# Feed-forward stage of a post-norm transformer layer: another order on GpSimd and ScalarE, and an inner dimension padded from 704 to 768

**Profiler page.** The page is one execution under the profiler, slowest core; times in us unless marked ns, Lnnn a source line. Parts: engine busy times, 40 slices in busy tenths (PEclk is TensorE's granted clock), DMA queues, the critical chain, the costliest instruction groups (busy, mean ns, idle before and its releaser), DMA issues. The chain is left out here.

```text
span 3766.0 us, 117960 instructions
## 1 busy us (share of the span) xinstructions
PE 3603.0 (96%) x44716; PEld 1849.0 (49%) x44716; DVE 3171.6 (84%) x3808; ACT 2655.1 (71%) x4945; POOL 576.6 (15%) x843
## 2 busy tenths in 40 slices
PE   9979999999998999999999999998999998999998
PEld 5514444444444444444354444444444435777776
DVE  7879898979897988898888979897989947888887
ACT  5628787878787878787787878787878883333433
POOL 0000000000000000000000000000000005777776
PEclk9969999999999999999999999999999998999999
DMA  7740202020202020111202020202020001111110
GB/s 207 188 69 5 40 5 39 6 40 5 39 5 40 5 40 15 30 27 19 39 5 39 5 40 5 39 5 40 5 39 7 5 5 48 42 39 40 42 40 24
DMA packets 103720, 129.59 MB, mean 34 GB/s; under 512 B 42604, under 2 KB 95492, under 8 KB 100252
## 3 DMA queue, kind: packets, MB, share of 16 engines
q1 hardware_dynamic: 103334, 123.41, 16.3%
HBM read 80.91 MB, written 41.94 MB: 33 GB/s over the span
## 5 line engine op out<-in xcount | busy, mean ns | idle before, releaser
L722 DVE TENSOR_REDUCE slot_max<-max_bank 128x1 f32<-128x1024 f32 x2048 | 2419.2, 1220 | 387.0 <-PE max_bank L545 382.6
L711 ACT ACTIVATE probs<-ring 128x512 f32<-128x512 f32 x4096 | 2238.3, 599 | 552.9 <-PE ring L545 502.0
L545 PE MATMUL ring<-q_stack,k_stack 104*32 104x512 bf16 x16384 | 1518.7, 383 | 69.4 <-issue 62.9
L545 PE MATMUL max_bank<-k_stack,q_stack 102*32 102x512 bf16 x16384 | 1321.1, 386 | 28.9 <-DMA k_stack<-k_parts 20.5
L576 PE MATMUL pv_bank<-probs,v_step 128*32 128x512 f32 x8192 | 1097.7, 598 | 26.4 <-issue 26.2
L545 PEld LDWEIGHTS ring<-q_stack,k_stack 104*32 104x32 bf16 x16384 | 500.3, 95 | 714.9 <-ACT probs L711 277.2
L545 PEld LDWEIGHTS max_bank<-k_stack,q_stack 102*32 102x32 bf16 x16384 | 503.8, 97 | 658.2 <-issue 284.2
L528 POOL TENSOR_TENSOR v_step<-ones 128x64 f32<-128x64 f32 x64 | 19.6, 305 | 2760.8 <-PE pv_bank L576 2760.7
L576 PEld LDWEIGHTS pv_bank<-probs,v_step 128*32 128x32 f32 x8192 | 279.1, 111 | 199.7 <-issue 34.6
L943 PE MATMUL gu_bank<-gate_up_T,xqT 128*128 128x352 f32 x1024 | 328.4, 464 | 1.6 <-ACT xqT L1035 1.5
L943 PEld LDWEIGHTS gu_bank<-gate_up_T,xqT 128*128 128x128 f32 x1024 | 185.4, 190 | 97.5 <-ACT xqT L1035 12.9
(11 more groups left out here) (100 smaller groups left out, 2020.2 us busy)
## 6 DMA issues: line engine op xcount, KB each, us to landing
k_stack<-k_parts SPq DMA_DIRECT2D x96, 256.0 KB
q_parts<-parts_q SPq DMA_DIRECT2D x64, 192.0 KB, 2.9
k_parts<-parts_k SPq DMA_DIRECT2D x64, 192.0 KB, 3.1
q_stack<-q_parts SPq DMA_DIRECT2D x15, 768.0 KB
xT<-in_xT SPq DMA_DIRECT2D x16, 512.0 KB, 3.8
context<-ctxn SPq DMA_DIRECT2D x64, 128.0 KB, 2.0
ctx_in<-context SPq DMA_DIRECT2D x64, 128.0 KB, 2.1
x_in<-in_x SPq DMA_DIRECT2D x64, 128.0 KB, 2.1
```

What stands on the lines that cost most here:

```text
L545: mm = nc.tensor.matmul(out[32 * s:32 * s + 32, cols:cols + QC], lhs[0:rows, at + 32 * s:at + 32 * s + 32], rhs[0:rows, rhs_at:rhs_at + QC ...
L711: nc.scalar.activation(probs[:, t % (2 * HG), :], ring[RING_AT["score", t] % 3][:], ACT.Exp).then_inc(exped, 1)
L722: nc.vector.tensor_reduce(smax[:, n:n + 1], mbank[n % 2][:], axis=AX.X, op=ALU.max).then_inc(mslot, 1)
```

**Old kernel.**

| what | value |
| --- | --- |
| time, median of 3 runs | 3763.78 us (3762.6 to 3766.06) |
| profiled execution | 3767.81 us, span 3766.0 us |
| last stage, 3150 to 3225 us: busy us of 75 | PE 75.00, PEld 52.88, DVE 65.56, ACT 29.27, POOL 58.41 |
| granted clock in that stretch | 1.00 |
| `out_tile` on ACT (L1066) | 600 ns, waits for `nbias` 162.5 us over 55 tiles |
| `x` on DVE (L1104) | 413 ns, waits for `rstd` 35.4 us over 54 tiles |
| second copies of `hqT` on ACT (L1051, L1052) | 363 ns and 260 ns |
| root of the first norm on POOL (L888, L890) | 0.19 us and 0.55 us, at 3407.86 and 3408.12 us |
| first norm's aggregate on DVE (L1089) | 3406.64 to 3406.82 us |

**Task.**

```python
# x: 8192 tokens x 256; w_gate, w_up: 704 x 256; w_down: 256 x 704; BLOCK = 16
def fp4_quant_dequant(x):
    xb = x.reshape(shape[:-1] + (shape[-1] // BLOCK, BLOCK))
    scale = jnp.max(jnp.abs(xb), axis=-1, keepdims=True) / 6.0
    scale = jnp.maximum(scale, jnp.float32(1e-12))
    xn = xb / scale
    idx = jnp.searchsorted(_MID, jnp.abs(xn))
    q = _GRID[idx] * jnp.sign(xn) * scale
    return q.reshape(shape)

def fp4_linear(x, w):
    return jnp.einsum('bsk,nk->bsn', fp4_quant_dequant(x), fp4_quant_dequant(w))

x = _layernorm(x + attention(x))
h = _silu(fp4_linear(x, w_gate)) * fp4_linear(x, w_up)
x = _layernorm(x + fp4_linear(h, w_down))
```

**Change tried.** GpSimd multiplies hq of a tile one iteration later, behind the next tile's reciprocal root. For that `h_small` and `h_scale` get two buffers. ScalarE writes the output tile one iteration later, behind the copy of `cT`. `hq` and the down weights get 64 more columns and rows of zeros, so that all six blocks have 128 rows, and the two copies of the last blocks of `hqT` become one.

```diff
--- before.py
+++ after.py
@@ -96,11 +96,11 @@
         self.nc.vector.tensor_reduce(self.amax, self.blocks(self.x), axis=mybir.AxisListType.X, op=mybir.AluOpType.max,
                                      apply_absolute_value=True).then_inc(self.done[0], 1)
 
-    def block_scale(self, used):
+    def block_scale(self, used, buffers=1):
 
         self.dve.wait_ge(self.done[0], self.n + 1)
         if used is not None:
-            self.dve.wait_ge(used, self.n)
+            self.dve.wait_ge(used, self.n + 1 - buffers)
         self.nc.vector.tensor_scalar(self.scale, self.amax, UP / 6.0, UP * 1e-12, mybir.AluOpType.mult,
                                      mybir.AluOpType.max).then_inc(self.done[1], 1)
 
@@ -174,6 +174,7 @@
         q_sems = [sem(f"wquant{i}") for i in range(7)]
         w_enlarged = sem("w_enlarged")
         w_done, wt_done, wt_evac = sem("w_done"), sem("wt_done"), sem("wt_evac")
+        pad_set = sem("down_pad_set")
         STORES = 16 * 4
         dst = {"q": scratch["q"], "k": scratch["k"]}
 
@@ -244,6 +245,11 @@
                 for n in "qk":
                     for j in range(2):
                         sp.wait_ge(stored[n][j], STORES * (CHUNKS // 2))
+
+            @block.gpsimd
+            def _(pool):
+                nc.gpsimd.memset(keep["down"][F % P:P, F // P, :], 0.0).then_inc(pad_set, 1)
+                pool.wait_ge(pad_set, 1)
 
             @block.tensor
             def _(pe):
@@ -801,10 +807,12 @@
         rstd = [sb(f"rstd{i}", [P, 1]) for i in range(2)]
 
         small1, big1, c1 = (sb(n, [P, E]) for n in ("x_small", "x_big", "x_c"))
-        small2, big2, c2 = (sb(n, [P, F]) for n in ("h_small", "h_big", "h_c"))
+        small2 = [sb(f"h_small{i}", [P, F]) for i in range(2)]
+        big2, c2 = (sb(n, [P, F]) for n in ("h_big", "h_c"))
         am1, sc1, rs1 = (sb(n, [P, NB1]) for n in ("x_amax", "x_scale", "x_inverse"))
-        am2, sc2, rs2 = (sb(n, [P, NB2]) for n in ("h_amax", "h_scale", "h_inverse"))
-        xq, hq = sb("xq", [P, E]), sb("hq", [P, F])
+        sc2 = [sb(f"h_scale{i}", [P, NB2]) for i in range(2)]
+        am2, rs2 = (sb(n, [P, NB2]) for n in ("h_amax", "h_inverse"))
+        xq, hq = sb("xq", [P, E]), sb("hq", [P, HT * P])
         sg, h = sb("silu_gate", [P, 2, F // 2]), sb("h", [P, F])
         G = ps("gu_bank", [P, 4, 512])
         HB, TB, OB, DB = ps("h_bank", [P, 512]), ps("t_bank", [P, 512]), ps("o_bank", [P, 512]), ps("d_bank", [P, 512])
@@ -829,7 +837,7 @@
             with eng.Fori(2, TILES // 4 - 1) as v:
                 for j in range(4):
                     body(v, j)
-            for i in range(TILES - 4, TILES + 4):
+            for i in range(TILES - 4, TILES + 5):
                 body(i // 4, i % 4)
 
         def tile(v, j, off):
@@ -859,7 +867,7 @@
                     load((n, 0, n))
 
                 def body(v, j):
-                    here, ahead, done = tile(v, j, 0), tile(v, j, 4), tile(v, j, -4)
+                    here, ahead, done = tile(v, j, 0), tile(v, j, 4), tile(v, j, -5)
                     if here and ahead:
                         sp.wait_ge(s["c_tr"], here[0] + 1)
                         sp.wait_ge(s["xb_done"], here[0] + 1)
@@ -879,8 +887,9 @@
                 nc.gpsimd.memset(eps[:], EPS).then_inc(mset, 1)
                 nc.gpsimd.memset(mone[:], -1.0).then_inc(mset, 1)
                 nc.gpsimd.memset(tie[:], FP4_TIE).then_inc(mset, 1)
+                nc.gpsimd.memset(hq[:, F:HT * P], 0.0).then_inc(mset, 1)
                 pool.wait_ge(const["bo"], 16)
-                pool.wait_ge(mset, 4)
+                pool.wait_ge(mset, 5)
 
                 def rsqrt(i, n):
 
@@ -896,6 +905,11 @@
                 def body(v, j):
                     if t := tile(v, j, 0):
                         rsqrt(0, t[0])
+                    if t := tile(v, j, -3):
+                        pool.wait_ge(s_q2[6], t[0] + 1)
+                        if positive(t[0]):
+                            pool.wait_ge(s["hb_tr"], t[0])
+                        scale(hq[:, 0:F], small2[t[2] % 2], sc2[t[2] % 2], NB2).then_inc(s["hq_done"], 1)
                     if t := tile(v, j, -2):
 
                         n = t[0]
@@ -904,7 +918,7 @@
                         pool.wait_ge(s["rs2_tie"], n + 1)
                         if positive(n):
                             pool.wait_ge(s_q2[4], n)
-                        scale(small2, h, rs2t, NB2).then_inc(s_q2[3], 1)
+                        scale(small2[t[2] % 2], h, rs2t, NB2).then_inc(s_q2[3], 1)
                     if t := tile(v, j, 1):
                         n, v2, j2 = t
                         pool.wait_ge(in_loaded[j2], 32 * (v2 + 1))
@@ -925,11 +939,6 @@
                         nc.gpsimd.tensor_tensor(nmean[:], mv[1][:, 0:1], mone[:], ALU.mult).then_inc(s["nmean2"], 1)
                         pool.wait_ge(s["nmean2"], n + 1)
                         nc.gpsimd.tensor_tensor(nbias[:], nmean[:], rstd[1][:], ALU.mult).then_inc(s["nbias2"], 1)
-                    if t := tile(v, j, -2):
-                        pool.wait_ge(s_q2[6], t[0] + 1)
-                        if positive(t[0]):
-                            pool.wait_ge(s["hb_tr"], t[0])
-                        scale(hq, small2, sc2, NB2).then_inc(s["hq_done"], 1)
 
                 over_tiles(pool, body)
 
@@ -997,8 +1006,7 @@
                         if positive(n):
                             pe.wait_ge(s["hb_done"], n)
                         for k in range(3, HT):
-                            w = min(P, F - k * P)
-                            mm = nc.tensor.transpose(TB[0:w, (k - 3) * P:(k - 2) * P], hq[:, k * P:k * P + w], ident[:])
+                            mm = nc.tensor.transpose(TB[:, (k - 3) * P:(k - 2) * P], hq[:, k * P:(k + 1) * P], ident[:])
                         mm.then_inc(s["hb_tr"], 1)
                     if t := tile(v, j, -1):
                         n = t[0]
@@ -1012,8 +1020,7 @@
                         if positive(n):
                             pe.wait_ge(s["z1"], n)
                         for k in range(HT):
-                            w = min(P, F - k * P)
-                            mm = nc.tensor.matmul(DB[:, 0:E], hqT[0:w, k * P:(k + 1) * P], keep["down"][0:w, k, :],
+                            mm = nc.tensor.matmul(DB[:, 0:E], hqT[:, k * P:(k + 1) * P], keep["down"][:, k, :],
                                                   start=k == 0, stop=k == HT - 1)
                         mm.then_inc(s["down"], 1)
 
@@ -1038,6 +1045,13 @@
                         if positive(t[0]):
                             act.wait_ge(s["wo_mm"], t[0])
                         nc.scalar.copy(cT[:], HB[:, 0:2 * P]).then_inc(s["cT_done"], 1)
+                    if t := tile(v, j, -5):
+                        n, v2, j2 = t
+                        act.wait_ge(s["nbias2"], n + 1)
+                        if positive(2 * v2 + j2 // 2):
+                            act.wait_ge(out_stored[j2 % 2], 16 * (2 * v2 + j2 // 2))
+                        nc.scalar.activation(ot[:, j2 % 2, :], z[:, j2 % 2, :], ACT.Identity, bias=nbias[:],
+                                             scale=rstd[1][:]).then_inc(s["out_done"], 1)
                     if t := tile(v, j, -3):
                         if positive(t[0]):
                             act.wait_ge(s["down"], t[0])
@@ -1048,25 +1062,14 @@
                     if t := tile(v, j, -3):
                         act.wait_ge(s["hb_tr"], t[0] + 1)
 
-                        nc.scalar.copy(hqT[:, 3 * P:5 * P], TB[:, 0:2 * P]).then_inc(s["hb_half"], 1)
-                        nc.scalar.copy(hqT[0:64, 5 * P:6 * P], TB[0:64, 2 * P:3 * P]).then_inc(s["hb_done"], 1)
+                        nc.scalar.copy(hqT[:, 3 * P:HT * P], TB[:, 0:3 * P]).then_inc(s["hb_done"], 1)
                     if t := tile(v, j, -2):
-                        enlarge(c2, small2, s_q2, t[0])
+                        enlarge(c2, small2[t[2] % 2], s_q2, t[0])
                     if t := tile(v, j, -1):
                         act.wait_ge(s["gate"], t[0] + 1)
                         if positive(t[0]):
                             act.wait_ge(s["h_done"], t[0])
                         nc.scalar.activation(sg[:], G[:, 0:2, 0:F // 2], ACT.Silu).then_inc(s["silu"], 1)
-                    if t := tile(v, j, -4):
-
-                        n, v2, j2 = t
-                        act.wait_ge(s["nbias2"], n + 1)
-                        if positive(2 * v2 + j2 // 2):
-                            act.wait_ge(out_stored[j2 % 2], 16 * (2 * v2 + j2 // 2))
-                        nc.scalar.activation(ot[:, j2 % 2, :], z[:, j2 % 2, :], ACT.Identity, bias=nbias[:],
-                                             scale=rstd[1][:]).then_inc(s["out_done"], 1)
-
-                s["hb_half"] = sem("f_hb_half")
                 over_tiles(act, body)
 
             @block.vector
@@ -1081,7 +1084,7 @@
                         dve.wait_ge(s["st1"], n + 1)
                     if gate:
```

(4 more changed lines are left out.)

**Estimate beforehand.** The prediction took TensorE to bound the feed-forward stage at 9.64 us per tile; 64 tiles x 0.34 us gave 22 us off 3764, so 3742 us, range 3735 to 3757 us.

**Outcome.** Change in run time: +0.24%.

| what | before | after |
| --- | --- | --- |
| median of 20 runs on the same chips | 3767.53 us | 3775.8 us |
| ratio of the times, 95% interval | | 1.0024, 1.0015 to 1.0032 |
| profiled span | 3766.0 us | 3780.8 us |
| mean time between two z on VectorE, last stage | 9.71 us | 9.89 us |
| last stage, busy us of 75: PE, DVE, POOL | 75.00, 65.56, 58.41 | 72.00, 70.45, 56.03 |

The kernel became slower by 0.24%, 9 us of 3768. The prediction was 22 us faster. The two profiled spans differ by 14.8 us, and the starts of y, the residual sum, say where. The first y of the last stage starts at 3121.5 us before and 3127.1 us after: 5.6 us of the difference lie ahead of the stage, and the profiled execution after, 3782.57 us, is 6.8 us above its own median.

The account below looks back on a forecast made before the run.

Parts of the forecast that it names:

- TensorE sets the pace: Feed-forward stage: TensorE bounds the kernel, a tile every 9.64 us, its pieces following each other with nothing between them.
- The terms named: TensorE, per tile: 0.28 us from padding the 64-row block and about 0.05 us on the transposes behind it, 0.33 us.
- VectorE gets x about 0.7 us sooner: VectorE, x: about 0.7 us sooner, but the gain turns into waiting, as ScalarE makes x_c only behind the hqT copy.
- strongest other side: hq behind the root comes too late for TensorE; period grows 0.15 us, to 3773 us; chance of slower 0.04.
- hq would end 0.5 us before TensorE needs it: GpSimd, hq behind the root: ends near 3409.1, 0.8 us before TensorE's use, still 0.5 us with the shorter period.
- the stall of the 64-row block: TensorE's down projection: the weight load of the 64-row block idles 0.33 us; padding to 128 rows takes away 0.28 us.
- Writing the output later: ScalarE: moving the output off the xqT copy is worth at most 0.05 us.

**Why the prediction was wrong.**

**Main cause.** In the last stage a round through VectorE and GpSimd sets the pace, not TensorE. The new GpSimd order, hq behind the next tile's root, makes that round 0.18 us longer, because VectorE's x now falls within GpSimd's hq and is held until hq ends. x took 1.13 us instead of 0.41 us. The new order alone, without padding and without the later output, gave the whole loss (ratio 1.0028, a tile every 9.89 us instead of 9.71 us). The old order put back in the changed kernel gave the time of before (ratio 1.0003, a tile every 9.70 us). And with x in a form that GpSimd doesn't hold up, in the changed kernel with its new order, a tile took 9.68 us (ratio 0.9996).

**"TensorE sets the pace" was false, and the sum fell with it.** The forecast took 0.34 us of TensorE's work off each of the 64 tiles and counted all of it, 22 us. (The terms named came to 0.33 us; the last 0.01 us had no row behind it.) The step rested on pieces of TensorE's work that followed each other without a gap. Padding the inner dimension to 768 shortened the down projection from 2.88 to 2.59 us, as forecast. Yet the padding alone gave a ratio of 0.9999, with the steps from tile to tile the same within 0.01 us. TensorE had only turned its work into waiting: from the output projection to gate it took 1.27 us instead of 0.87 us, waiting for a copy by ScalarE. The pieces added up to almost the interval because TensorE's own work happened to be almost as long as the round. TensorE's busy share hardly tells the two apart: it read 100% before, and with the new order alone, where a tile took 9.89 us instead of 9.71 us for the same work, still 99.5 to 99.7%. The chain that ended last misled in the same way: it put 16% of the span on TensorE before, and 4% as soon as the padding alone was in, at an unchanged time. The interval that the prediction set against the pieces, 9.64 us, was a count of 56 in a window of 540 us; from first to last start it is 9.71 us, which left a little room that was read as none.

**How the round works.** GpSimd's waits for VectorE add up to the whole loss (us in total, times, longest; kernel before, then after):

```profile
POOL rs_tie L903 <- DVE h_inverse L109: 72.7, 55, 1.7
POOL xq L893 <- DVE x_small L135: 20.3, 56, 0.4
```

```profile
POOL rs_tie L917 <- DVE h_inverse L109: 56.0, 55, 1.0
POOL var_eps L897 <- DVE mean_var L1092: 26.3, 55, 2.2
POOL xq L902 <- DVE x_small L135: 19.6, 54, 0.4
```

Per tile that is 1.32 + 0.36 = 1.68 us before and 1.02 + 0.48 + 0.36 = 1.86 us after, 0.18 us more. The wait ahead of rs_tie got shorter, but a new one came ahead of the root, which needs the mean of the next tile.

From the end of hq the round goes: x, h_scale, x_amax, h_inverse on VectorE, rs_tie and h_small on GpSimd, x_big and the rest on VectorE, and back to hq. The kernel before took 2.09 us from the end of hq (3407.90) to rs_tie (3409.99), since the root and x came in between, and 6.24 us from rs_tie to the next hq (3416.23). In the kernel after, hq to rs_tie took 1.02 us (3410.64 to 3411.66), 1.07 us less, although x took 0.72 us longer. But hq starts only behind the aggregate and the root, so rs_tie to hq took 7.40 us (to 3419.06) in this tile and 7.56 us (3401.70 to 3409.26) in the one before it. That is 1.16 and 1.32 us more, so these two tiles lose 0.09 and 0.25 us, and the mean of the stage is 0.18 us. Without the hold, x would have ended at 3410.07 and h_inverse some 0.7 us sooner. By this estimate, from the rows after, the new order would then have been a gain; no run here removed the hold altogether.

**"VectorE gets x about 0.7 us sooner" was false.** The wait for the root did go, 35.4 us over 54 tiles before and none after. In its place x grew by 0.7 us, and x_big from 0.80 to 1.04 us, by the hold behind GpSimd's h_small. The prediction named that VectorE and GpSimd may slow each other, but only as its strongest other side, at 3773 us and with a chance of 0.04. That the size was close to the 3775.8 us that came is luck, for the way was another: it took the harm to be a late hq for TensorE, and the harm came by way of VectorE. The forecast that hq would end 0.5 us before TensorE needs it was false too: TensorE waited 0.49 us for it in the tile read, 22.5 us over 55 tiles. But with the new order alone TensorE had next to no such wait (0.5 us in all), and the loss was the same, so this wait isn't what costs the time.

**What the hold is.** In all 53 tiles that start from 3160 to 3680 us in the kernel after, x starts within hq and ends 0.14 to 0.16 us behind it, and x_big starts within h_small and ends 0.27 to 0.30 us behind that. The kernel before has this hold on x_big too (0.80 us on the mean); there x starts when hq is over. The sum y (412 ns), which reads one operand from PSUM, keeps its length where it starts within GpSimd's xq, and so do the statistics of z (0.42 us), which read one tensor, within h_small. With x in the form that also writes an accumulator (the multiplication by the root left out) x ran beside hq in 0.54 us and the interval fell from 9.89 to 9.68 us. The next plain operation, h_scale, was then held instead and grew from 0.17 to 0.54 us.

The Trainium skill, SBUF — State Buffer, section "Who interferes with whom", says that VectorE and GpSimd share one pair of ports as an exclusive lock, which a plain tensor_scalar can need in a two-port mode and an operation with two inputs in SBUF needs for its second input, that the accumulating form doesn't, and that the engine that issues second is blocked for the whole instruction. The traces agree in all of this: x at 1.13 us and x_big at 1.04 us are held, x in the accumulating form at 0.54 us and y at 0.41 us are not.

**What held.** The padding removed the stall of the 64-row block: 0.29 us, against 0.28 us forecast. The Trainium skill, TensorEngine Tiling (Array Packing), section "Key Properties", says that a change of tiling mode drains TensorE. That would fit the two idle stretches of the weight load here, 0.33 us before the 64-row block and 0.33 us before the 128-row load behind it, both gone with full rows; no run shows that the block of 64 rows counts as such a change. Writing the output later did free xqT, but with nothing to win from it: in the changed kernel with GpSimd's old order ScalarE waited for TensorE there (94.9 us over 55 tiles), and the time was that of before.

**A control on the pace.** With one small GpSimd product left out (the tie factor, 0.28 us and its gap of 0.08 us), the intervals were the same with and without the padding, 9.68 us. They fell by 0.03 us and not by 0.36 us. GpSimd's h_small then started ahead of VectorE's x_small, which took 1.40 us instead of 0.43 us; that this swallowed the gain is read from the timeline, and no run isolates it. So the round too can't be summed from durations: what is taken out in one place can come back as a hold in another.

**What to carry to other kernels.**

A busy share of 100% with pieces end to end doesn't make an engine the pace. Before an engine's saving is counted, add up the dependent round through the other engines, and divide first to last start by the number of intervals, not a window by a count: 9.71 us here and not 9.64 us. Where VectorE and GpSimd run side by side, look at what each long GpSimd instruction will overlap after a change of order. Here a plain tensor_scalar or an operation with two inputs in SBUF that started within one ended only behind it, while operations with one tensor in SBUF (y, the statistics, the accumulating form) kept their length. In the kernel before, x_small stood only 0.09 us ahead of h_small, so a small shift decides which one waits.

**What the hardware showed that was not expected.**

- VectorE's plain x (256 elements, 0.41 us alone) is stretched to end 0.15 us behind GpSimd's hq, and in the same kernel x_big and x_small, which have two inputs in SBUF, end 0.27 to 0.30 us behind the GpSimd instruction that they start in. Even h_scale with 44 elements is held, from 0.17 to 0.54 us.
- The accumulating form of the same operation isn't held. It takes 0.54 us, and 0.08 us more for the read of the accumulator.
- The hold works the other way too. GpSimd's xq took 1.27 us where it started within VectorE's h_big (kernel before and after) and 0.62 us where it started 0.07 us ahead of it (without the tie factor); VectorE's h_big then grew from 0.85 to 1.29 us.
